# A gated-attention macaron block on eight cores: Wf set up by column halves, first rows made by ScalarE, and FFN and transposes of the first and last stages placed anew

### What does this kernel compute?

```python
# x: (1, 16384, 1024), all f32
def ffn(a):                                  # Wf: 1024 x 1024
    sa = max(absmax(a, rows), 1e-12) / 127;  sw = max(absmax(Wf, columns), 1e-12) / 127
    return (round(a / sa) @ round(Wf / sw)) * sa * sw      # int8 values, exact sum

x = x + 0.5 * ffn(layernorm(x))              # first FFN
u = layernorm(x)
q, k = u @ Wq, u @ Wk                        # 512 columns, 16 heads of 32
v, g = u @ Wv, u @ Wg                        # 1024 columns, 16 heads of 64
gk = log_sigmoid(u @ Wgk1 @ Wgk2 + bgk2) / 16
h_t = h_{t-1} * exp(gk_t) + k_t v_t^T;  o_t = (q_t / sqrt(32)) h_t    # per head
o = o * rsqrt(mean(o * o) + 1e-5) * gnw * silu(g)
x = x + o @ Wo
x = x + 0.5 * ffn(layernorm(x))              # second FFN, the same Wf
```

### What was edited?

Wf is loaded and treated in eight steps of 256 rows by 512 columns, all four steps of the left column half ahead of the right half, and the column scales are made for each half. ScalarE instead of VectorE subtracts the mean, scales and rounds the first two row tiles; it rounds five Wf steps instead of three, and makes the high parts of Wv behind the first of them. TensorE runs the first FFN's left half, then its right half. In short round 0 the FFN of the next round's first tile stands behind all of v, and that of the second tile behind the first half of k; the transposes of the rounded rows go into the middle of a product with Wv. In all short rounds the second key transpose has a PSUM bank of its own. In the last stage the second FFN alternates between two pairs of banks, and those of tiles 12 to 15 all stand behind the last product with Wo, the last two in the banks that the products with Wo left.

```diff
+
+    A_ROUND = (0, 1, 2, 4, 6)
...
+    def wf_step(x, i):
+
+        h, p = i // 4, i % 4
+        return x[:, 2 * p * D:(2 * p + 2) * D].rearrange("p (c x) -> p c x", x=D)[:, :, h * 512:(h + 1) * 512]
...
+    def tk_bank(r, il):
+
+        return unit_bank["k", r, 0] if il == 1 and not is_main(r) else 2
...
@@ -234,7 +249,7 @@
         for il in range(2):
             for h in range(2):
                 plan_v(r, il, h)
-                if not is_main(r) and il == 1:
+                if 0 < r < NP and il == 1:
                     plan_f1(r + 1, h)
...
@@ -242,6 +257,8 @@
         for u in range(2):
             if is_main(r) and more:
                 plan_f1(r + 1, u)
+            if r == 0:
+                plan_f1(1, u)
             plan_k(r, u)
         if is_main(r):
             for u in range(4):
...
@@ -262,36 +279,48 @@
 
     def pe_setup(e):
         e.wait_ge(*at("v_const"))
-        for c in range(8):
-            e.wait_ge(d_wf[c], 16)
-            if c >= 2:
...
+        def turn(i):
+            e.wait_ge(d_wf[i], 16)
+            if i >= 2:
+                e.wait_ge(*at("v_wft", i - 2))
             for j in range(8):
-                ins = e.transpose(bank(2 * (c % 2) + j // 4)[:, (j % 4) * 128:(j % 4 + 1) * 128],
-                                  WFS[:, c * D + j * 128:c * D + (j + 1) * 128], IDF[:, :])
-            done(ins, "t_wft", c)
...
+                ins = e.transpose(PS[i % 2][:, j * 128:(j + 1) * 128],
+                                  wf_step(WFS, i)[:, j // 4, (j % 4) * 128:(j % 4 + 1) * 128], IDF[:, :])
+            done(ins, "t_wft", i)
+
+        def scales(h):
+            e.wait_ge(*at("v_dg", h))
             ins = e.matmul(bank(4 + h), KHN[:, 0:128], DG[:, h * 512:(h + 1) * 512], start=True, stop=True)
-        done(ins, "t_rsb")
+            done(ins, "t_rsb", h)
+
+        for i in range(5):
+            turn(i)
         pe_uq(e, 0, 0)
         pe_uq(e, 0, 1)
-        e.wait_ge(*at("a_dgs"))
-        e.wait_ge(*at("a_uq", 0, 1))
+        scales(0)
+        for i in range(5, 8):
+            turn(i)
+        scales(1)
         for h in range(2):
-            ins = e.matmul(bank(6 + h), KHN[:, 0:128], DGS[:, h * 512:(h + 1) * 512], start=True, stop=True)
-        done(ins, "t_abc")
-        for dt in range(8):
...
+            for dt in range(8):
+                i = 4 * h + dt // 2
+                e.wait_ge(*at("a_wfr" if i in A_ROUND else "v_wfr", i))
+                if h + dt == 0:
+                    e.wait_ge(*at("v_wft", 7))
+                    e.wait_ge(*at("a_uq", 0, 1))
+                for il in range(2):
                     ins = e.matmul(f1_bank(0, il, h), UQT[:, il * D + dt * 128:il * D + (dt + 1) * 128],
                                    WF[:, dt * D + h * 512:dt * D + (h + 1) * 512], start=(dt == 0), stop=(dt == 7))
                     if dt == 7:
                         done(ins, "t_f1", 0, il, h)
+            if h == 0:
+                for k in range(2):
+                    e.wait_ge(*at("a_dgs", k))
+                    ins = e.matmul(bank(6 + k), KHN[:, 0:128], DGS[:, k * 512:(k + 1) * 512], start=True, stop=True)
+                done(ins, "t_abc")
 
     def pe_uq(e, n, il):
-        e.wait_ge(*at("v_t1", n, il))
+        e.wait_ge(*(at("v_t1", n, il) if n > 0 else at("a_t1", il)))
         for dt in range(8):
             ins = e.transpose(bank(6 + il).bitcast(BF16)[:, dt * 128:(dt + 1) * 128],
                               T1[:, dt * 128:(dt + 1) * 128], IDB[:, :])
...
@@ -321,22 +350,25 @@
                               src[:, dt * 128:(dt + 1) * 128], IDF[:, :])
         done(ins, "t_u", n, il)
 
-    def pe_v(e, r, il, h):
+    def pe_v(e, r, il, h, between=()):
+
         if h == 0:
             e.wait_ge(*at("a_uh", r, il))
-        if r == 0 and il + h == 0:
-            e.wait_ge(*at("g_wvl", 7))
-            e.wait_ge(*at("a_wvh", 7))
         ps = unit(e, "v", r, il, h)
         n = 0
         for x, lo in ((UTH, 0), (UTH, 1), (UTL, 0)):
             if x is UTL and h == 0:
                 e.wait_ge(*at("v_ul", r, il))
             for dt in range(8):
+                if (r, il, h) == (0, 0, 0) and n < 16:
+                    e.wait_ge(*at("g_wvl" if lo else "a_wvh", dt))
                 c = lo * 8 * D + dt * D + h * 512
                 ins = e.matmul(ps, x[:, dt * 256 + il * 128:dt * 256 + (il + 1) * 128], WV[:, c:c + 512],
                                start=(n == 0), stop=(n == 23))
                 n += 1
+                for k, other in between:
+                    if k == n:
+                        other()
         done(ins, "t_v", r, il, h)
 
     def pe_z(e, r):
@@ -398,12 +430,10 @@
...
@@ -398,12 +430,10 @@
 
     def pe_tk(e, r, il):
         e.wait_ge(*at("v_kt", r, 1))
-        if il == 1 and not is_main(r):
-            e.wait_ge(*at("a_khn", r, 0))
         if r > NP and il == 0:
             e.wait_ge(*at("v_or", r - 1, 1, 1))
         for mc in range(4):
-            ins = e.transpose(bank(2)[:, mc * 128:(mc + 1) * 128],
+            ins = e.transpose(bank(tk_bank(r, il))[:, mc * 128:(mc + 1) * 128],
                               KT[:, mc * 256 + il * 128:mc * 256 + (il + 1) * 128], IDF[:, :])
         done(ins, "t_tk", r, il)
 
...
@@ -500,12 +530,21 @@
                     n += 1
             done(ins, "t_wo", t, h)
 
+    def f2_bank(t):
+
+        return 2 + 2 * (t % 2) if t < ntm - 2 else 6 * (t % 2)
+
     def pe_f2(e, t):
         e.wait_ge(d_uq[t % 2], 16 * (NM + t // 2))
         for h in range(2):
-            e.wait_ge(*(at("v_f2", t - 1, h) if t > 0 else at("v_or", NR - 1, 1, h)))
+            if t < 2:
+                e.wait_ge(*at("v_or", NR - 1, 1, 1))
+            elif t < ntm - 2:
+                e.wait_ge(*at("v_f2", t - 2, h))
+            else:
+                e.wait_ge(*at("v_x3", t, h))
             for dt in range(8):
-                ins = e.matmul(bank(2 + h), UQT[:, (t % 2) * D + dt * 128:(t % 2) * D + (dt + 1) * 128],
+                ins = e.matmul(bank(f2_bank(t) + h), UQT[:, (t % 2) * D + dt * 128:(t % 2) * D + (dt + 1) * 128],
                                WF[:, dt * D + h * 512:dt * D + (h + 1) * 512], start=(dt == 0), stop=(dt == 7))
             done(ins, "t_f2", t, h)
...
@@ -520,18 +559,21 @@
                 pe_z(e, r)
                 pe_v(e, r, 1, 0)
                 pe_gk(e, r)
-                pe_uq(e, r + 1, 0)
+                pe_v(e, r, 1, 1, between=((12, lambda: pe_uq(e, r + 1, 0)),))
+                pe_uq(e, r + 1, 1)
+                pe_f1(e, r + 1, 0)
+                pe_qk(e, "k", WK, r, 0)
+                pe_f1(e, r + 1, 1)
             else:
                 pe_z(e, r)
                 pe_v(e, r, 0, 1)
                 pe_gk(e, r)
-                pe_uq(e, r + 1, 0)
-                pe_v(e, r, 1, 0)
-            pe_uq(e, r + 1, 1)
...
+                pe_v(e, r, 1, 0, between=((16, lambda: pe_uq(e, r + 1, 0)),))
+                pe_uq(e, r + 1, 1)
+                pe_f1(e, r + 1, 0)
+                pe_v(e, r, 1, 1)
+                pe_f1(e, r + 1, 1)
+                pe_qk(e, "k", WK, r, 0)
             pe_u(e, r + 1, 0)
             pe_qk(e, "k", WK, r, 1)
             pe_u(e, r + 1, 1)
...
@@ -576,15 +618,17 @@
                 pe_s(e, r, 1)
         pe_wo(e, 0)
         pe_ms(e, NR - 1, 1)
-        for t in range(1, ntm + 2):
-            if t < ntm:
-                pe_wo(e, t)
...
+        for t in range(1, ntm):
+            pe_wo(e, t)
+            if 2 <= t < ntm - 2:
                 pe_f2(e, t - 2)
+        for t in range(ntm - 4, ntm):
+            pe_f2(e, t)
 
 
     AMX, IST, SL, RS, AA = (ST[:, 2 * i:2 * i + 2] for i in range(5))
     IS2, LNV, LN2 = ST[:, 10:12], ST[:, 12:14], ST[:, 14:16]
+    MID = STB[:, 0:2]
 
     def dve_setup(e):
...
@@ -601,35 +645,69 @@
         e.tensor_scalar(MASK[:, :], colf, pidx, None, ALU.is_ge)
         e.tensor_scalar(IDF[:, :], colf, pidx, None, ALU.is_equal)
         done(e.tensor_scalar(IDB[:, :], colf, pidx, None, ALU.is_equal), "v_const")
-        dve_stats(e, 0)
-        for c in range(8):
-            e.wait_ge(*at("t_wft", c))
...
+        def mean(il):
+            e.wait_ge(d_x[il], 16)
+            bn(e, row(il), il)
+            e.drain()
+            done(e.tensor_scalar(MID[:, il:il + 1], MV[:, 2 * il:2 * il + 1], -1.0, None, ALU.mult), "v_mean", il)
+
+        def largest(i):
+            e.wait_ge(*at("t_wft", i))
+            done(e.tensor_reduce(AMC[:, i * 8:(i + 1) * 8], PS[i % 2][:, :].rearrange("p (n x) -> p n x", x=128),
+                                 AX.X, ALU.max, apply_absolute_value=True), "v_wft", i)
+
+        def scales(h):
+            c = slice(4 * h, 4 * h + 4)
+            e.drain()
+            e.tensor_reduce(AMX8[:, c], AMC[:, 32 * h:32 * h + 32].rearrange("p (c n) -> p n c", n=4), AX.X, ALU.max)
+            e.drain()
+            e.tensor_scalar(SL8[:, c], AMX8[:, c], 1e-12, 1.0 / 127.0, ALU.max, op1=ALU.mult)
+            e.drain()
```

(218 more changed lines are left out.)

10 lines of the change are left out of this document (removed).

### Where does the old version spend its time?

How to read it: one execution, slowest core, us unless ns; L and a number is a source line. 1 busy time by engine, 2 the same in 40 slices (tenths; PEclk the granted TensorE clock), 3 DMA queues, 4 the chain that set the end, 5 groups by cost and what they waited for, 6 DMA issues and landing times.

```text
span 1152.3 us, 21753 instructions; the slowest of 8 cores (1148.7 to 1152.8 us)
## 1 busy us (share of the span) xinstructions
PE 1095.4 (95%) x8468; PEld 713.1 (62%) x8468; DVE 657.8 (57%) x1075; ACT 317.4 (28%) x556; POOL 193.4 (17%) x334
## 2 busy tenths in 40 slices
PE   4589899999999999999999999999999999999996
PEld 3245464678668668768767767757858634444442
DVE  6766757634654655555555565464432366666665
ACT  1522413122532532531531541441441410000000
POOL 1888888800000000000000000000000000000000
PEclk9788999999999999999999999999999999999998
DMA  8534343311012012012012012020027123444432
GB/s 273 140 92 136 103 129 112 127 37 56 20 37 74 20 37 75 19 38 75 20 37 74 20 38 74 2 56 38 1 70 221 59 56 100 145 139 128 129 110 91
DMA packets 58597, 92.43 MB, mean 80 GB/s; under 512 B 36608, under 2 KB 36608, under 8 KB 58496
## 3 DMA queue, kind: packets, MB, share of 16 engines
q1 hardware_dynamic: 37088, 71.12, 19.4%
q0 software_dynamic: 4224, 14.68, 4.1%
q10 hardware_dynamic: 17184, 5.25, 2.3%
HBM read 53.81 MB, written 29.36 MB: 72 GB/s over the span
## 4 chain that ended last, share of the span: by engine, by line
PE 90%; DVE 4%; DVEq 2%; issue 1%; ACT 1%; DMA 1%; ACTq 0%
PE PS L337 17%; PE PS L376 17%; PE PS L392 15%; PE PS L499 15%; PE PS L305 6%; PE PS L508 5%; PE PS L461 3%; PE PS L481 2%; PE PS L320 2%; PE PS L442 2%; PE PS L469 2%; PE PS L360 1%; DVEq L642 1%; PE PS L406 1%; PE PS L425 1%
## 5 line engine op out<-in xcount | busy, mean ns | idle before, releaser
L499 PE MATMUL PS<-WV,WQ 128*128 128x512 bf16 x768 | 169.9, 382 | 2.8 <-ACT R L1014 2.8
L337 PE MATMUL PS<-WV,UTH 128*128 128x512 bf16 x704 | 162.1, 384 | 1.6 <-ACT UTH L949 1.6
L499 PEld LDWEIGHTS PS<-WV,WQ 128*128 128x128 bf16 x768 | 75.5, 98 | 95.0 <-issue 5.9
L392 PE MATMUL PS<-UTH,WG 128*128 128x256 bf16 x1024 | 129.0, 273 | 0.0
L1228 POOL TENSOR_SCALAR HBD<-HS,PAR 128x256 f32<-128x256 f32 x32 | 18.3, 585 | 654.8 <-PE PS L469 534.0
L337 PEld LDWEIGHTS PS<-WV,UTH 128*128 128x128 bf16 x704 | 67.6, 99 | 86.1 <-issue 11.9
L392 PEld LDWEIGHTS PS<-UTH,WG 128*128 128x128 bf16 x1024 | 98.8, 98 | 17.6 <-issue 4.6
L376 PE MATMUL PS<-UTH,WK 128*128 128x256 bf16 x704 | 87.5, 273 | 0.0
L337 PE MATMUL PS<-WV,UTL 128*128 128x512 bf16 x352 | 83.2, 379 | 0.0
L305 PE MATMUL PS<-WF,UQT 128*128 128x512 bf16 x320 | 74.9, 388 | 1.6 <-ACT UQT L938 1.6
L376 PEld LDWEIGHTS PS<-UTH,WK 128*128 128x128 bf16 x704 | 68.9, 98 | 11.6
(11 more groups left out here) (176 smaller groups left out, 1655.1 us busy)
## 6 DMA issues: line engine op xcount, KB each, us to landing
XS<-x SPq DMA_DIRECT2D x20, 512.0 KB, 4.6
x2s<-XS SPq DMA_DIRECT2D x16, 512.0 KB, 2.9
os<-OFS SPq DMA_DIRECT2D x16, 512.0 KB, 2.6
WQ<-os SPq DMA_DIRECT2D x16, 512.0 KB, 5.4
WK<-x2s SPq DMA_DIRECT2D x16, 512.0 KB, 4.6
y<-WK SPq DMA_DIRECT2D x16, 512.0 KB, 2.6
WG<-wf SPq DMA_DIRECT2D x8, 512.0 KB, 14.2
WQ<-wv SPq DMA_DIRECT2D x4, 512.0 KB, 20.1
```

Of the source, the lines that this page charges most:

```text
L337: ins = e.matmul(ps, x[:, dt * 256 + il * 128:dt * 256 + (il + 1) * 128], WV[:, c:c + 512], start=(n == 0), stop=(n == 23))
L392: ins = e.matmul(ps[:, m * 256:(m + 1) * 256], WG[:, c:c + 128], x[:, dt * 256:(dt + 1) * 256], start=(n == 0), stop=(n == 23))
L499: ins = e.matmul(ps, OT[t % 4][:, b:b + 128], WV[:, c:c + 512], start=(n == 0), stop=(n == 23))
```

### How long did it take before?

| | us |
|---|---|
| time, median of 3 runs | 1154.3 (1154.11 to 1155.88) |
| the profiled execution's own time | 1154.77 |
| its span on the eight cores | 1148.7 to 1152.8 |
| TensorE busy in the span | 1095.4 (95%) |
| VectorE, ScalarE, GpSimd busy | 657.8, 317.4, 193.4 |
| DMA, mean | 80 GB/s |

### Did it help?

Run time went down by 0.68%.

The kernel became faster, but by little more than a third of what was forecast: 1146.34 and 1147.64 us against 1154.11 to 1155.88 us before, ratio 0.9932 with an interval of 0.9908 to 0.9956. That is about 8 us where 21 were forecast, and outside the range of 1127 to 1140 us. The ratios of the experiments are to a later set of runs of the kernel before, 1152.99 to 1155.65 us and one of 1170.03 us, which is counted in.

The account below looks back on a forecast made before the run. The prediction took TensorE to bound the kernel, with the change acting where TensorE waits. Last stage 5, round 0 6.5, rounds 1 and 2 5.3, spare bank 2 and set-up 2.5 sum to 21 us: 1133 us, range 1127 to 1140.

Parts of the forecast that it names:

- GpSimd's low parts end some 3 us later, ahead of their use: Set-up and round 0: GpSimd's low parts of the weights end some 3 us later, still before they are needed.
- Filling round 0's gap is worth 6.5 us: Short round 0: the product with Wv fills TensorE's waits before the first FFN and its lowered clock goes, about 6.5 us.
- the spare bank: Short rounds: a spare bank takes the 2.5 us wait in front of the key transposes, perhaps 2 us staying won.
- Rounds 1 and 2 give 5.3 us of transpose waits and lowered clock: Short rounds 1 and 2: some 3.8 us of transpose waits go, with 1 to 2 us of lowered clock, 5.3 us.
- The last stage gives 5 us: Last stage: VectorE's row work for tile 15 runs under TensorE's work, winning about 5 of a 5.1 us wait.
- The set-up gives 2.5 us: Set-up: VectorE sheds row work and Wf is rounded earlier, ScalarE gets more; 2.5 us, between loss 2 and gain 6.

### Why was the prediction wrong?

The direction was right and the size was not: 21 us were forecast and about 8 came (1146.34 and 1147.64 us against 1154.11 to 1155.88). By the medians of the eight cores the stages gave 9.2 us.

The main cause is a run of GpSimd that held up one small VectorE instruction. The new set-up lets ScalarE make the high parts of Wv later, so GpSimd works on the low parts of Wk until 76.0 us on core 0, while VectorE comes to its cast of Wgk1 at 70.5 us. The cast of 128 by 128 elements took 5.63 us there and 5.07 to 6.43 us on all eight cores, against 0.22 to 0.69 us before, and it ended some 0.1 us behind GpSimd's last instruction. TensorE waited 3.3 us for Wgk1, and VectorE's list behind the cast started more than 5 us late. With GpSimd made to pause for the cast and nothing else changed, the cast took 0.22 us, round 0 fell from 56.5 to 51.0 us and the time to 1140.7 to 1142.0 us.

The Trainium skill's page "SBUF — State Buffer", section "Who interferes with whom", says that VectorE and GpSimd share a port pair by an exclusive lock, that a cast whose operands meet certain conditions can contend for it, and that the loser is blocked for the whole instruction of the other. Before the change the trace agrees: a cast that came in the last or last-but-one instruction of the run (one every 0.63 us) was let in when that one ended. After the change it does not: a cast that came earlier waited not for one instruction but for all of the run, eight to eleven of them. The measurement decides here.

Step by step:

- *GpSimd's low parts end some 3 us later, ahead of their use.* This is the step that failed. They ended 3.9 us later, and they were indeed ready ahead of use; no wait of TensorE for them appears. But the forecast asked only who needs GpSimd's results, and not which VectorE instruction runs beside GpSimd. Before, the cast met at most the last 1.3 us of GpSimd's run; after, it met 5 to 6.4 us of it.
- *Filling round 0's gap is worth 6.5 us.* The mechanism was right and the gain was eaten. The round became 1.8 us shorter, and 1.0 us of that comes from the spare bank (that of the second key transpose, judged below). With the cast freed it was 7.3 us shorter than before (58.3 to 51.0), that is 6.3 without the spare bank. The lowered clock of the first FFN product (5.68 us) did go: 3.62 us.
- *Rounds 1 and 2 give 5.3 us of transpose waits and lowered clock.* This step failed too. They gave 1.7 and 1.0 us, and 1.9 of these 2.7 us are the spare bank's: 0.8 us is left for the term. TensorE's wait for the rounded rows went, but VectorE's list was not followed. VectorE now waited for TensorE, 2.40 us on core 1, since the transposes stood behind 16 matmuls; then came the decay, and only behind it the FFN's result that frees the bank of the next product with Wv. TensorE waited 1.9 to 3.3 us there in round 1. The wait was moved, not removed. With the transposes behind 8 matmuls instead, the wait on that core was 1.18 us and the time 1141.4 to 1144.6 us. And the lowered clock of these rounds stood, before, on three of the eight cores alone, the slowest among them: 4.60 to 5.05 us for the product behind the wait of round 1, where the other five kept 3.62.
- *The last stage gives 5 us.* It gave 3.7 us. TensorE's 5.1 us wait became 1.6 us, now for the DMA transpose of the last tile. But the end is VectorE's: its closing passes over the last four tiles, 2.83 us apart, run back to back from 1131.65 to 1142.80 us on core 0, and TensorE's last product ends at 1139.06. The forecast followed TensorE's wait and the transposes, and did not add up these passes.
- *The set-up gives 2.5 us.* By itself it gave 1.3 us up to the first product with Wv. Counting what it did to GpSimd it was a loss: with the set-up of before and the rest of the change the kernel took 1143.6 to 1144.2 us, some 3 us less than with the whole change.
- *The spare bank gives 2 of 2.5 us.* This held, with more than was forecast: from the first key transpose to the end of the state product each of the three rounds takes 2.70 us in place of 3.66, 2.9 us in all. TensorE still waits for ScalarE's copy of the transposed keys, but once a round, some 0.5 us in front of the state product, where it waited 0.8 and 0.35 us.

With GpSimd paused for the cast and the transposes behind 8 matmuls, both at once, the kernel took 1135.6 to 1136.8 us, inside the forecast range. So these two delays of VectorE make up 10 to 11 us of the 13 to 14 us that the time was short of the forecast; by the medians of the cores they make up 7.4 of 11.8 us. Alone they gave some 6 and 4 us of time. Freeing the cast alone made round 1 longer by 2.7 us in the median, as its wait grew to some 3 us on all cores and the product behind it ran at a lowered clock (5.20 us for 3.61). Even with both, rounds 1 and 2 stay some 3 us short of their 5.3 us.

What stays open: why this cast is shut out for the whole run, and whether the shared port does it. Another VectorE instruction, the subtraction of a row mean, 0.75 us alone, took 0.99 us during the same run of GpSimd: there the two engines took turns, and GpSimd's next subtraction took 1.12 us in place of 0.67. Nor do the runs settle why the same wait of 2.8 us in the last stage lowered the clock on some cores and not on others (behind it the same 96 matmuls took 22.4 to 22.6 us on five cores and 20.9 on a sixth).

### What carries over to other kernels?

When one engine's list is shifted in time, look not only at who needs its results but at what it then runs beside: here a move of a few microseconds on GpSimd cost VectorE five. Where an idle gap of the busiest engine is filled, walk the list of the engine that ended the gap; if its work has an order of its own, the wait comes back at the next buffer that it frees. Put a hand-over between two engines near the moment at which its input is ready: here, behind 8 matmuls of the filler instead of 16, it was worth some 4 us of time. And read a loss of clock on more than the slowest core before counting on its return.

### What did the runs show of the hardware?

- A 128 by 128 VectorE cast from f32 to bf16, 0.22 us with GpSimd idle, took 5.07 to 6.72 us when it came some 5 us or more before the end of GpSimd's back-to-back subtractions, on all eight cores of the kernel after and of that with the transposes behind 8 matmuls. It ended with the run and not with the instruction in progress; GpSimd lost nothing by it (5.05 us for eight, as before). Where it came in the last-but-one subtraction, as on five cores of two other kernels, it ended 0.1 us behind that one, while the last ran.
- A VectorE subtraction of 128 by 1024 f32 elements and GpSimd's subtractions took turns. With GpSimd paused for the cast, the first such VectorE instruction afterwards took 0.99 to 1.00 us in place of 0.75 on all eight cores, and GpSimd's next 1.12 to 1.13 in place of 0.67.
- Short waits of TensorE cost more than themselves. In round 1, with GpSimd paused for the cast, waits of 2.72 to 3.03 us on eight cores were all followed by a product at 5.14 to 5.30 us in place of 3.61, and so were those of 2.19 to 2.51 us with the old set-up; behind 0.70 to 1.91 us it kept 3.61 us in the kernels of this document. It isn't the length alone: in the kernel after, one core kept 3.61 us behind 2.98 us and another fell to 5.19 us behind 2.97 us.
